# A fused state-space and gated-MLP kernel: the first block's silu product set amid the residual sums of the tile ahead, and the low-rank chain of the last tile reordered

**Profiler page.** How to read it: one execution, slowest core, us unless ns; L and a number is a source line. 1 busy time by engine, 2 the same in 40 slices (tenths; PEclk the granted TensorE clock), 3 DMA queues, 4 the chain that set the end, 5 groups by cost and what they waited for, 6 DMA issues and landing times.

```text
span 1075.4 us, 12943 instructions
## 1 busy us (share of the span) xinstructions
PE 1030.4 (96%) x4827; PEld 856.4 (80%) x4827; DVE 540.5 (50%) x725; ACT 418.0 (39%) x638; POOL 70.3 (7%) x61
## 2 busy tenths in 40 slices
PE   3678999999999999999999999999999999999997
PEld 3567888878887888878888788878888788887886
DVE  6876344464436454473545644374444644454333
ACT  4646333453325332353324533254233543344231
POOL 3600000010000100010000100001000100000000
PEclk9889999999999999999999999999999999999999
DMA  5920010020000210020100200010100201000001
GB/s 170 252 63 27 1 40 1 1 78 20 20 0 10 68 32 7 0 78 0 39 0 0 78 20 20 0 55 23 39 0 0 78 3 36 0 0 40 1 1 39
DMA packets 23172, 35.94 MB, mean 33 GB/s; under 512 B 4046, under 2 KB 11018, under 8 KB 22122
## 3 DMA queue, kind: packets, MB, share of 16 engines
q1 hardware_dynamic: 23146, 35.62, 10.8%
HBM read 27.14 MB, written 8.47 MB: 33 GB/s over the span
## 4 chain that ended last, share of the span: by engine, by line
PE 82%; DVE 6%; ACT 6%; issue 2%; DMA 1%; SPq 1%; DVEq 0%; ACTq 0%
PE ring L1239 16%; PE ring L1241 15%; PE ring L1240 15%; PE down L1241 7%; PE down L1240 7%; PE down L1239 7%; PE ring L1305 7%; PE td L1240 2%; PE td L1241 2%; PE td L1239 2%; PE ring L1269 1%; ACT low_hi L638 1%; ACT low_lo L631 1%; ACT low_hi L630 1%; DVE resid L1107 1%
## 5 line engine op out<-in xcount | busy, mean ns | idle before, releaser
L1239 PE MATMUL ring<-xT_hi,wgs_hi 128*128 128x512 f32 x704 | 277.9, 395 | 3.7 <-DVE silu L1079 3.7
L1240 PE MATMUL ring<-xT_lo,wgs_hi 128*128 128x512 f32 x704 | 274.3, 390 | 0.0
L1241 PE MATMUL ring<-xT_hi,wgs_lo 128*128 128x512 f32 x704 | 274.3, 390 | 0.0
L1079 DVE TENSOR_TENSOR silu<-silu,ring 128x512 f32<-128x512 f32 (+1 forms) x88 | 60.5, 687 | 254.9 <-PE ring L1305 254.4
L1239 PEld LDWEIGHTS ring<-xT_hi,wgs_hi 128*128 128x128 f32 x704 | 132.5, 188 | 34.1 <-DVE silu L1079 7.2
L670 ACT CAST act_hi<-silu 128x512 fp32r<-128x512 f32 (+1 forms) x88 | 54.7, 621 | 260.8 <-DVE silu L1079 260.8
L1241 PEld LDWEIGHTS ring<-xT_hi,wgs_lo 128*128 128x128 f32 x704 | 132.2, 188 | 28.0
L1240 PEld LDWEIGHTS ring<-xT_lo,wgs_hi 128*128 128x128 f32 x704 | 132.3, 188 | 26.6
L1239 PE MATMUL down<-wds_hi,act_hi 128*128 128x512 f32 (+1 forms) x352 | 137.6, 391 | 0.0
L1241 PE MATMUL down<-wds_hi,act_lo 128*128 128x512 f32 (+1 forms) x352 | 137.1, 390 | 0.0
L1240 PE MATMUL down<-wds_lo,act_hi 128*128 128x512 f32 (+1 forms) x352 | 137.1, 389 | 0.0
(11 more groups left out here) (183 smaller groups left out, 1166.9 us busy)
## 6 DMA issues: line engine op xcount, KB each, us to landing
toep<-kernel_rows SPq DMA_DIRECT2D x32, 256.0 KB, 3.7
x_in<-in_x SPq DMA_DIRECT2D x28, 256.0 KB, 3.4
out_x<-resid SPq DMA_DIRECT2D x7, 1024.0 KB, 4.5
stage<-in_L_cond_W_gate SPq DMA_DIRECT2D x10, 256.0 KB, 3.8
stage<-in_L_cond_W_up SPq DMA_DIRECT2D x10, 256.0 KB, 4.2
stage<-in_L_cond_W_down SPq DMA_DIRECT2D x10, 256.0 KB, 4.8
resid<-in_x SPq DMA_DIRECT2D x1, 1024.0 KB, 7.7
out_x<-resid SPq DMA_DIRECT2D x4, 256.0 KB, 2.2
```

The lines of the kernel that those rows point to most:

```text
L1079: dve.tensor_tensor(silu, silu, self.bank(t, ("u", fc))[0:rows, 0:tok], ALU.mult)\
L1239: pe.matmul(out, lh, rh, start=start, stop=False)
L1240: pe.matmul(out, lh, rl, start=False, stop=False)
L1241: return pe.matmul(out, ll, rh, start=False, stop=stop)
```

**Timings so far.**

- time, median of 3 runs: 1078.33 us (1077.47 to 1081.3)
- profiled execution: 1077.17 us, its span 1075.4 us
- TensorE (PE) busy: 1030.4 us, 96%
- VectorE (DVE) busy: 540.5 us, 50%
- ScalarE (ACT) busy: 418.0 us, 39%
- granted TensorE clock, mean: 0.992 of full speed
- chain that ended last: PE 82%, DVE 6%, ACT 6%
- starts of back-to-back matmuls near the boundary at 966 us: 966.36, 966.59: 0.23 us apart

**Reference program.**

```python
def lora_add(base, inp, A, B):
    Ab = A[layer_idx][lora_indices]
    Bb = B[layer_idx][lora_indices]
    t = jnp.einsum('bri,bni->bnr', Ab, inp)
    return base + jnp.einsum('bor,bnr->bno', Bb, t) * SCALE
gate = lora_add(jnp.einsum('bnh,fh->bnf', x, W_gate), x, A_gate, B_gate)
up = lora_add(jnp.einsum('bnh,fh->bnf', x, W_up), x, A_up, B_up)
act = jax.nn.silu(gate) * up
down = lora_add(jnp.einsum('bnf,hf->bnh', act, W_down), act, A_down, B_down)
...
x = x + _L0_cond_ref(x, ...)      # the convolution
x = x + _L1_cond_ref(x, ...)      # the gated MLP; F = 1376, H = 512, rank 16
```

**Patch.** Three edits. In VectorE's order the product of silu and up of the next tile's block 0 (`gated`) now stands between the second and the third of a tile's four residual sums, and once ahead of the loop; it stood at the head of the tile, behind all four. ScalarE's first cast of each low-rank part signals by itself (`first_hi`), so that VectorE can subtract while the second and third cast still run; for the down adapter the cast of the upper rows now comes last of the three. In the last tile the `td` products of the last block are issued ahead of one channel of the block before.

```diff
--- before.py
+++ after.py
@@ -627,7 +627,7 @@
 
         def shift_high(kind):
 
-            act.copy(self.low_hi[kind][0:LROWS, 0, :], self.low_f[kind][0:LROWS, :])
+            act.copy(self.low_hi[kind][0:LROWS, 0, :], self.low_f[kind][0:LROWS, :]).then_inc(sem("first_hi"), 1)
             return act.copy(self.low_lo[kind][LROWS:P, 0, :], self.low_f[kind][0:LROWS, :])
 
         def last_high(at):
@@ -643,8 +643,8 @@
             for c in range(self.groups):
                 act.wait_ge(sem("td_free"), self.groups * t + c + 1)
                 if self.stacked:
-                    act.copy(self.low_hi[2][LROWS:P, 0, :], self.low_f[2][LROWS:P, :])
-                    shift_high(2).then_inc(sem("td_hi"), 1)
+                    shift_high(2)
+                    act.copy(self.low_hi[2][LROWS:P, 0, :], self.low_f[2][LROWS:P, :]).then_inc(sem("td_hi"), 1)
                 else:
                     act.copy(self.low_hi[2][:, c, :], self.low_f[2][:, :]).then_inc(sem("td_hi"), 1)
 
@@ -1032,7 +1032,7 @@
 
         def low_parts(at):
             for m in range(2):
-                dve.wait_ge(sem("low_hi"), self.low(at + 1, m, 0) + 1)
+                dve.wait_ge(sem("first_hi"), 3 * (at + 1) + m + 1)
                 low_rest(m)
 
         def last_parts(at):
@@ -1043,6 +1043,7 @@
                 masked(self.low_f[m][LROWS:LROWS + SPARE, :], self.bank(at + 1, (kind, 0))[rows, 0:tok],
                        self.lora_mask[rows, 0, :]).then_inc(sem("spare_masked"), 1)
             for m in range(2):
+                dve.wait_ge(sem("low_hi"), self.low(at + 1, m, 0) + 1)
                 dve.wait_ge(sem("last_hi"), self.low(at + 1, m, 0) + 1)
                 last_rest(m).then_inc(sem("low_ready"), 1)
 
@@ -1054,14 +1055,30 @@
             dve.wait_ge(sem("td_full"), groups * t + c + 1)
             masked(self.low_f[2][:, :], self.td_ps[c][:, 0:tok], self.lora_mask[:, c, :]).then_inc(sem("td_free"), 1)
 
-        def down_parts(t, c):
-            dve.wait_ge(sem("td_hi"), groups * t + c + 1)
+        def down_parts(t, c, last):
             if self.stacked:
+                dve.wait_ge(sem("first_hi"), 3 * t + (3 if last else 5))
                 low_rest(2)
+                dve.wait_ge(sem("td_hi"), groups * t + c + 1)
                 last_rest(2).then_inc(sem("td_ready"), 1)
             else:
+                dve.wait_ge(sem("td_hi"), groups * t + c + 1)
                 dve.tensor_tensor(self.low_lo[2][:, c, :], self.low_f[2][:, :], self.low_hi[2][:, c, :].bitcast(F32),
                                   ALU.subtract).then_inc(sem("td_ready"), 1)
+
+        def gated(t, fc):
+            silu = self.silu[0:features(fc)[1], :]
+            dve.wait_ge(sem("silu_ready"), FC * t + fc + 1)
+            dve.wait_ge(sem("ring_full"), self.use(t, ("u", fc)) + 1)
+
+            dve.tensor_tensor(silu, silu, self.bank(t, ("u", fc))[0:features(fc)[1], 0:tok], ALU.mult)\
+                .then_inc(sem("ring_free"), 2)
+
+        def add_down(t, channels):
+            for j in channels:
+                dve.wait_ge(sem("down_full"), ht * t + j + 1)
+                dve.tensor_tensor(self.resid[:, j, :], self.down_ps[j][:, :], self.resid[:, j, :], ALU.add)\
+                    .then_inc(sem("down_free"), 1)
 
         def tile(t, last):
             for fc in range(FC):
@@ -1072,16 +1089,12 @@
                 if fc > 0:
                     split_down(t, fc)
                 rows = features(fc)[1]
-                silu = self.silu[0:rows, :]
-                dve.wait_ge(sem("silu_ready"), FC * t + fc + 1)
-                dve.wait_ge(sem("ring_full"), self.use(t, ("u", fc)) + 1)
-
-                dve.tensor_tensor(silu, silu, self.bank(t, ("u", fc))[0:rows, 0:tok], ALU.mult)\
-                    .then_inc(sem("ring_free"), 2)
-                if fc == 0:
+                if fc > 0:
+                    gated(t, fc)
+                else:
                     split_down(t, fc)
                 dve.wait_ge(sem("act_hi"), FC * t + fc + 1)
-                dve.tensor_tensor(self.act_lo[0:rows, fc % 2, :], silu, self.act_hi[0:rows, fc % 2, :].bitcast(F32),
+                dve.tensor_tensor(self.act_lo[0:rows, fc % 2, :], self.silu[0:rows, :], self.act_hi[0:rows, fc % 2, :].bitcast(F32),
                                   ALU.subtract).then_inc(sem("act_ready"), 1)
                 if not last:
                     for key in self.ssm_at.get(fc, []):
@@ -1098,14 +1111,15 @@
                 down_masked(t, c)
                 if self.stacked and not last:
                     low_parts(t)
-                down_parts(t, c)
+                down_parts(t, c, last)
             if self.stacked and not last:
                 last_parts(t)
             dve.wait_ge(sem("resid_ready"), t + 1)
-            for j in range(ht):
-                dve.wait_ge(sem("down_full"), ht * t + j + 1)
-                dve.tensor_tensor(self.resid[:, j, :], self.down_ps[j][:, :], self.resid[:, j, :], ALU.add)\
-                    .then_inc(sem("down_free"), 1)
+            ahead = ht if last else ht // 2
+            add_down(t, range(ahead))
+            if not last:
+                gated(t + 1, 0)
+                add_down(t, range(ahead, ht))
 
         for step in self.plan:
             if step[0] == "G":
@@ -1126,6 +1140,7 @@
             last_parts(-1)
         else:
             low(-1)
+        gated(0, 0)
         with dve.Fori(0, self.tiles - 1) as t:
             tile(t, False)
         tile(self.tiles - 1, True)
@@ -1370,7 +1385,7 @@
             for fc in range(1, FC):
                 if fc > 1:
                     gate_up(t, fc)
-                if fc == FC - 1 and not last:
+                if fc == FC - 1:
                     break
                 down_lora(t, fc - 1)
                 down(t, fc - 1)
@@ -1379,7 +1394,10 @@
                         if key[0] in "UC":
                             ssm(t + 1, t, key)
             if last:
+                down_lora(t, FC - 2)
+                down(t, FC - 2, range(max(ht - 1, 0)))
                 down_lora(t, FC - 1)
+                down(t, FC - 2, range(ht - 1, ht))
                 down(t, FC - 1)
                 lora_out(t)
                 return
```

**Outcome.** Faster: a run takes 0.66% less time than it did.

The changed kernel takes 1072.13 us (median of 6 runs, 1071.59 to 1075.83) beside 1079.87 us for the kernel before (6 runs, 1077.47 to 1081.3): the ratio is 0.9934, 95% interval [0.9919, 0.9948]. It is faster by 0.5 to 0.8%. The profiled execution took 1071.59 us, its span 1069.8 us.

The account below looks back on a forecast made before the run. TensorE, busy for 96% of the span, was taken to bound the kernel. Gains of 4.8 us at the boundaries and 1.4 us in the last tile, 6.2 us from 1078.33, gave 1072.2 us, range 1070.0 to 1075.3.

Parts of the forecast that it names:

- 0.68 us at each boundary, seven times: Inner tile boundaries: TensorE's up product of block 1 regains 0.58 us start and about 0.1 us slower matmul; 4.8 us in all.
- The product finds silu ready, and the later sums hold nobody up: VectorE at boundaries: product starts behind two sums at about 967.6; later sums end as before, about 3 us before down products.
- Between inner tiles the overlap shortens only a chain that TensorE does not wait for.: Low-rank chain between inner tiles: running the subtraction beside ScalarE's casts was given no gain in the sum.
- The last tile, 0.68 us from the td products issued ahead of one channel and 0.68 us from the subtraction run beside the casts: Last tile, 1.5 us wait ahead of lora_out: earlier td and overlapped subtraction together shorten the end by 1.4 us.
- The rival, a product that holds back the sums until block 0's td waits: VectorE's order at boundaries: net loss of 0.2 us a tile, ending near 1079.5 us; called unlikely, slower given 0.04.

**Why the time was right, and which step was wrong.**

The main cause of the 0.7% is one wait per tile boundary that is gone. TensorE needs a bank of the ring, the three PSUM banks that gate and up products and transposes share, and VectorE frees it with the product of silu and up of the next tile's first block. In the kernel before, this product stood behind the four residual sums, which add the finished down banks to `resid` (2.49 us), and TensorE lost 0.68 us at each of the seven inner boundaries: 0.58 us until its matmul started and 0.10 us in a slower first matmul. In the changed kernel the matmul starts 0.23 us behind the one before it, and the loop from its first up matmul of block 1 to the last boundary's takes 864.36 us instead of 869.42 us, 5.06 us less. The stretch from there to `lora_out`, the product that completes the down banks at the end, is 1.49 us shorter: 1.36 us is the wait ahead of `lora_out`, 0.10 us the slower first matmul of the last boundary. The start of the profiled execution took 0.93 us longer; as starts scatter by 4 us between traces, that can't be put to the change.

**The total.** Forecast were 1072.2 us and 6.2 us of gain; measured were 1072.13 us, with 6.55 us gained in the two traces' loop and end. The medians lie further apart (7.7 us, ratio 0.9934 [0.9919, 0.9948]). That the time agrees to 0.1 us is luck: the forecast subtracted from 1078.33 us, the median of three runs, and over six runs the kernel before takes 1079.87 us. The stretch ahead of the loop scatters by almost as much as the loop gained: in the traces of five kernels the first up matmul of block 1 starts between 99.69 and 103.92 us. So single times of such kernels say less than stretches cut at the same instruction. What makes up the 1.2 us between the two figures of the gain stays open.

**0.68 us at each boundary, seven times.** Right. The forecast measured the late start against the spacing of 0.23 us between matmuls and did not take the idle time shown ahead of the matmul (0.40 us), which would have given 2.9 us in place of 4.8. The loop gained 5.06 us, and with the product moved alone 4.95 us. Seven late starts and the six slower first matmuls that lie between the cuts make 4.7 us; against the kernel with td alone moved, whose loop is that of the kernel before and took 869.14 us, the gain is 4.78 us. The Trainium skill, "Perfetto Trace Analysis", section "Identifying the Most-Contended Engine", says that matmul busy time is a poor measure of how close a kernel is to its limit, and sends one to the busy share of the weight loads, among others. This case agrees on the matmuls, 96% before and after, but the weight loads' share does not move either (80% and 80%). What does show a late bank is the idle time ahead of a weight load: with the early signals and the product behind the sums the matmul's row shows no wait at a boundary, while the weight load's row still shows 0.30 us, and 0.13 us are lost.

**The product finds silu ready, and the later sums hold nobody up.** Right in its effect: in the changed kernel they end at 965.94, 3.30 us ahead of the next down product (969.24), and no wait of TensorE for a down bank appears. Two details were wrong. The forecast had the later sums end when they did before; with the product moved alone they end 3.33 us behind the first 96-row matmul of the low-rank part (961.41 to 964.74), before 2.72 us (966.13 to 968.85). And it let the product follow the first pair at once; in the changed kernel it waits 0.51 us for silu, for the reason that follows.

**"Between inner tiles the overlap shortens only a chain that TensorE does not wait for."** This step, on letting VectorE's low-rank subtractions run beside ScalarE's casts, was wrong. TensorE does not wait for that chain itself, but on VectorE the residual sums stand behind the chain's last instruction, and the product, for which TensorE did wait, stands behind the sums. The last of the chain's three subtractions (0.68 us) ran behind ScalarE's last cast before and runs beside it now, and the sums start 0.35 us ahead of the first 96-row low-rank matmul instead of 0.23 us behind it, so 0.58 us earlier. With the signals and the td order in place and the product back behind all four sums, the kernel still took only 1075.16 us beside 1079.72 us (ratio 0.9944 [0.9924, 0.9964]), the pause on TensorE was gone from all seven boundaries, and the loop was 4.14 us shorter. The td order has no part in that: moved alone, it left the boundaries' waits as they were (3.7 us in eight, with the one ahead of the loop). So the change holds two cures of one wait of 0.68 us: the place of the product takes all of it, the signals all but 0.13 us. The two do not add up: 4.95 and 4.14 us alone, 5.06 us together. By luck the mistake cost the sum nothing: the place of the product, which was costed, takes the whole wait by itself and leaves the signals nothing more to give; a forecast that had counted both in full would have been some 4 us too fast, and one for the signals without the product, by the step as it stood, 4 us too slow.

**The last tile, 0.68 us from the td products issued ahead of one channel and 0.68 us from the subtraction run beside the casts.** Right. With td alone moved the wait of 1.52 us fell to 0.84 us; with the signals as well it fell to 0.16 us. The 0.16 us that stay are what the forecast's 1.4 us leave of the 1.52 us.

**The rival, a product that holds back the sums until block 0's td waits.** It did not come. In the changed kernel `td` of block 0 starts 0.24 us behind the matmul before it, as it did in the kernel before. Its price does not come out either: 0.2 us lost at each of seven boundaries is 1.4 us, which gives 1079.7 us without the gain of the last tile and 1078.3 us with it, not 1079.5 us.

The Trainium skill, "Perfetto Trace Analysis", section "Optimization Strategy", takes a gap that repeats on the engine that should be full as a sign that buffers may be too few. Here the gap of 0.40 us repeated at each boundary, ahead of a bank of a ring of three; the runs removed it twice without a further bank, once by the order of one engine's instructions and once by earlier signals to it. Whether a fourth bank in the ring would have done so too was not tried.

**What to carry to other kernels.**

When one engine waits for an instruction of another, all that stands ahead of that instruction in its own order belongs to the wait, also the chain that no one seems to wait for. An edit that shortens any of it can take the wait away, and two such edits need not add: here they gave 4.95 and 4.14 us alone and 5.06 us together. Cost a pause from the spacing of the instructions around it, not from the idle time that the profile shows. To prove a gain of some microseconds in a kernel whose start scatters by four, cut the traces at the same instructions and compare the stretches.

**What the runs showed of the chip that was not expected.**

- In the kernel with the early signals and the product behind the sums, the matmul into the freed bank follows the one before it after 0.26 us instead of 0.23 us, with no idle time in the matmul row. It still shows 0.50 us in place of 0.39 us, and the next one starts 0.33 us behind it (969.20 to 969.53). So a late weight load of 0.30 us costs 0.10 us more than the later start. Behind the full pause of 0.40 us the extra is the same (969.49 to 969.82 in the kernel before).
- Letting ScalarE's casts signal one by one cost 0.02 us in the chain of the last tile: they start 0.65 and 0.63 us apart (1060.95, 1061.60, 1062.23), before 0.63 and 0.63 us.
